# Sixteen token scatters moved from the second phase into the last steps of the first

**Profiler page.** How to read it: one execution, slowest core, us unless ns; L and a number is a source line. 1 busy time by engine, 2 the same in 40 slices (tenths; PEclk the granted TensorE clock), 3 DMA queues, 4 the chain that set the end, 5 groups by cost and what they waited for, 6 DMA issues and landing times.

```text
span 2421.2 us, 40792 instructions
## 1 busy us (share of the span) xinstructions
PE 2274.7 (94%) x13218; PEld 1966.0 (81%) x13218; DVE 1516.6 (63%) x3602; ACT 898.6 (37%) x1943; POOL 1221.2 (50%) x1168
## 2 busy tenths in 40 slices
PE   8999999999999999999999999998889879999886
PEld 6888888888888888888888888886778768888674
DVE  5566655566655776666666676655345335878798
ACT  4333333333333333333333342322434335444444
POOL 1344443444443336555444543455456555677667
PEclk9999999999999999999999999999889889999999
DMA  4212212112211111221111111006433325887886
GB/s 163 70 61 70 79 65 87 67 62 70 79 62 62 44 35 36 70 79 62 62 44 36 39 41 44 28 18 271 168 99 120 99 90 174 275 266 240 286 308 218
DMA packets 112204, 257.22 MB, mean 106 GB/s; under 512 B 21619, under 2 KB 23283, under 8 KB 109057
## 3 DMA queue, kind: packets, MB, share of 16 engines
q1 hardware_dynamic: 83776, 187.35, 22.4%
q0 software_dynamic: 27936, 67.22, 8.5%
q10 hardware_dynamic: 288, 0.04, 0.0%
HBM read 160.36 MB, written 105.26 MB: 110 GB/s over the span
## 4 chain that ended last, share of the span: by engine, by line
PE 77%; DVE 11%; issue 5%; ACT 2%; another core or an unknown queue 2%; DMA 2%; DVEq 1%; POOL 1%; ACTq 0%; SPq 0%; POOLq 0%
PE banks L115 22%; PE banks L117 22%; PE banks L116 22%; PE banks L121 6%; PE banks L755 2%; DVE xc L1111 2%; DVE b_Y L1111 1%; PE banks L492 1%; DVE b_small L1646 1%; DVE b_XL L1108 1%; PE banks L530 1%; DVE b_Y L1108 1%; PE banks L782 1%; DVEq L1611 1%
## 5 line engine op out<-in xcount | busy, mean ns | idle before, releaser
L115 PE MATMUL banks<-W 128*128 128x512 f32 (+1 forms) x2040 | 752.3, 369 | 11.1 <-DVE W L1108 8.3
L117 PE MATMUL banks<-W 128*128 128x512 f32 (+1 forms) x2040 | 718.2, 352 | 0.0
L116 PE MATMUL banks<-W 128*128 128x512 f32 (+1 forms) x2040 | 715.7, 351 | 0.0
L115 PEld LDWEIGHTS banks<-W 128*128 128x128 f32 x2040 | 387.7, 190 | 59.0 <-issue 8.8
L117 PEld LDWEIGHTS banks<-W 128*128 128x128 f32 x2040 | 386.7, 190 | 55.0
L116 PEld LDWEIGHTS banks<-W 128*128 128x128 f32 x2040 | 388.3, 190 | 46.6
L826 ACT ACTIVATE W<-banks 128x512 fp32r<-128x512 f32 x320 | 191.1, 598 | 521.5 <-DVE banks L1108 229.0
L1703 POOL TENSOR_TENSOR W<-S,W 128x512 fp32r<-128x512 f32 (+1 forms) x249 | 322.7, 1323 | 107.4 <-ACT W L826 106.8
L1703 POOL TENSOR_TENSOR X<-X,B 128x1024 f32<-128x1024 f32 x32 | 76.8, 2400 | 490.8 <-DMA X<-in_x 490.8
L826 ACT ACTIVATE W<-S 128x512 fp32r<-128x512 f32 (+1 forms) x256 | 161.7, 653 | 220.5 <-DVE S L1108 213.3
L115 PE MATMUL banks<-W,b_XL 128*128 (+1 forms) x644 | 202.1, 314 | 34.3 <-issue 28.2
(11 more groups left out here) (164 smaller groups left out, 4515.7 us busy)
## 6 DMA issues: line engine op xcount, KB each, us to landing
RG<-ys SPq DMA_DIRECT2D x128, 256.0 KB
XT<-in_xT SPq DMA_DIRECT2D x32, 512.0 KB
X<-in_x SPq DMA_DIRECT2D x32, 512.0 KB, 3.6
x1d<-X SPq DMA_DIRECT2D x64, 256.0 KB
wd<-RG SPq DMA_DIRECT2D x32, 512.0 KB, 3.9
W<-wd SPq DMA_DIRECT2D x16, 1024.0 KB, 13.0
out<-b_Y SPq DMA_DIRECT2D x64, 256.0 KB
zd<-X SPq DMA_DIRECT2D x52, 256.0 KB, 2.0
```

The source lines that it names most:

```text
L115: e.matmul(o, ll, rh, start=start, stop=False, skip_group_check=True)
L116: e.matmul(o, lh, rl, start=False, stop=False, skip_group_check=True)
L117: return e.matmul(o, lh, rh, start=False, stop=stop, skip_group_check=True)
```

**Timings so far.**

| what | number |
|---|---|
| time, median of 3 runs | 2411.08 us |
| profiled execution | 2423.02 us |
| its span | 2421.2 us |
| TensorE (PE) busy | 2274.7 us, 94% |
| VectorE (DVE) busy | 1516.6 us, 63% |
| ScalarE (ACT) busy | 898.6 us, 37% |
| GpSimd (POOL) busy | 1221.2 us, 50% |
| chain that ended last, by engine | PE 77%, DVE 11%, issue 5%, DMA 2%, POOL 1% |
| mean granted TensorE clock | 0.976 |

**Task.**

```python
def step(carry, kvq):                      # attention stand-in, per token
    W, b = carry
    k, v, q = kvq
    g = 2.0 / d_h * (W @ k + b - v)
    W = W - LR * jnp.outer(g, k)
    b = b - LR * g
    return ((W, b), W @ q + b)

x = layernorm(x + attn(x))                 # the scan above, over each sequence
shared = silu(X @ sW1 + sb1) @ sW2 + sb2
activation = sqrt(softplus(X @ routing_W.T + expert_bias))
top_vals, top_idx = top_k(activation, 2)
routed = sum over the 2 chosen experts of top_val * (silu(X @ rW1[e] + rb1[e]) @ rW2[e] + rb2[e])
x = layernorm(x + shared + routed)
```

**Modification.** In the second group, 24 tiles have 48 scatters. Before, step 29 and step 30 of the first phase issue 16 each, and the other 16 stand one by one in steps 2 to 17 of the second phase. After, step 29 and step 30 issue 18 each, and step 31, the last, issues 12. In step 31 one of the 12 stands ahead of the residual (xb), and the other 11 behind it and ahead of o_part of the step's two tiles; in the other steps the order is as before, with the scatters that are left over at the step's end.

```diff
-SCATTERS = [[3] * 10, [8, 8]]
+SCATTERS = [[3] * 10, [9, 9, 6]]
@@ gpsimd_program, the loop over the steps t of the first phase
         next(scattered, None)
         next(scattered, None)
         next(scattered, None)
+        if not more:
+            for _ in scattered:
+                pass
         o_part(t, 0)
         next(scattered, None)
         if more:
```

**Forecast.** The prediction took TensorE to bound both phases, with GpSimd's order holding the two touched stretches. It summed 24 us lost at the transition and 21 us won in the second phase to +3 on 2411.08: 2413 us, 8 in 10 between 2402 and 2424.

**After the run.** The kernel needs nearly the same time, 0.26% more.

The kernel after takes 2415.75 us (median of 25 runs) against 2409.2 us before (median of 26 runs): a ratio of 1.0026, 95% interval 1.0015 to 1.0037, so 6.3 us slower (3.6 to 8.9 us). The forecast was 2413 us, 2402 to 2424.

The account below looks back on a forecast made before the run.

Parts of the forecast that it names:

- The transition, forecast as 24 us lost: Where the phases meet: slot 0 would start near 1728 instead of 1703.6, held by scatters ahead of the last inverse roots.
- the last residual 8 us later: End of first phase: five more scatters ahead of the residual push it back some 8 us, about 4 showing on VectorE.
- the eleven scatters that stand between this residual and the inverse roots of the last two tiles: Step 31: about seven at 3.2 us during loads, four at 1.3 us, 27 us in all; roots begin near 1714.
- 14.5 us until the operand of slot 0: Phase transition: time from the last inverse roots to the split of slot 0's operand, taken over from the trace before.
- slot 0's first product near 1728: Start of second phase: roots near 1714 plus 14.5 us let slot 0 start near 1728, against 1703.6 before.
- The strongest way to faster: Scatters land quicker than 3.2 us after the weights: transition loses 16 us, second phase gains 23.5, 2403.5 us; faster 0.28.
- The second phase, forecast as 21 us won: First 17 steps: 89.8 us with scatters against 66.3 us for the next 17; up to 23.5 us, counted as 21.
- its opening: Both phases: TensorE bounds them, but the two stretches the change touches hang on GpSimd's order; no size given.
- The sum, forecast as +3 us: Whole kernel: 24 us lost less 21 us won on 2411.08, a near balance, written as 2413 us.
- its whole path through the roots: Phase transition: scatters delay the last inverse roots to near 1714, and slot 0 follows 14.5 us after them.

**Why the time came out where it was forecast.**

**The main cause.** The change takes a cost of about 18 us out of the second phase and pays 23.6 us for it where the phases meet, in GpSimd's waits for scatters to land. Twenty scatters of GpSimd now stand where the phases meet (1657 to 1708 us in the trace after), in place of seven before; 16 of them start while the weight chunks and the bias rows come in, until about 1703, and each waits until the second one before it has landed. GpSimd's waits for landings there grew from 10.9 to 29.0 us; the last tiles' inverse roots and the gather of the first slot stand behind them in its program; TensorE had no matmul from 1685 to 1709 us. With six scatters in flight in place of two, and all else as in the kernel after, the waits were gone and the kernel took 2385.97 us on another chip, where the kernel before took 2401.9 us and the kernel after, by its ratio of 1.0026, would take 2408.1 us. That is 22 us less than after and 0.67% less than before, with TensorE's first product of the second phase back from 23.6 to 2.4 us behind the kernel before. So nearly all of the loss at the transition is the landing waits.

**The transition, forecast as 24 us lost: right, and for the reason given.** The prediction put the last residual 8 us later. Measured from a point ahead of the change that both traces share (the common point, GpSimd's power for the second group's weights), it came 8.8 us later (122.4 against 131.2 us). It put the eleven scatters that stand between this residual and the inverse roots of the last two tiles at 27 us; they took 23.9 us (1685.15 to 1709.06), since the last four went 1.27 us apart once the weights had come, as was reckoned, and the others took a little less than assumed (2.7 us apiece in place of 3.2). From the roots it counted 14.5 us until the operand of slot 0, the first 128 tokens of the second phase, was ready; it took 15.2. It put slot 0's first product near 1728; it came at 1724.44, in a trace whose common point lies 2.7 us earlier. From the common point that is 173.0 against 149.4 us: 23.6 us. The strongest way to faster, scatters that land quickly enough to lose only 16 us, was thus not taken: they did go faster after the weights, but too few of them stood there.

**The second phase, forecast as 21 us won: right in direction, less certain in size.** In the two traces the stretch from slot 0's send to slot 17's fell from 89.8 to 65.8 us, 24.0 us, and the next 17 slots took 66 us in both. By times, sixteen repeated scatters put back into the steps 2 to 17 of the kernel after cost 17.7 us (2425.76 against 2408.1 us). The forecast lies between the two. It came from comparing two stretches of one trace, the 17 slots with scatters and the 17 without, and not from a mechanism: its opening, that both stretches hang on GpSimd's order, is borne out where the phases meet; in the second phase 18 us more of GpSimd's work between slots 0 and 17 left the time as it was, as the next paragraph but one tells.

**The sum, forecast as +3 us: it was +6.3 us (3.6 to 8.9).** The prediction's own terms, 24 - 21 on 2411.08, give 2414 and not the 2413 us that it wrote; beside the rest this is nothing. What was off is the size of a small difference between two large terms. A loss of 23.6 us and a gain of 17.7 us give 5.9 us, near the measured 6.3, and by this the gain is the term that was put too high, by about 3 us. Two other runs agree: with six scatters in flight slot 0 starts 2.4 us later than before and the kernel is 15.9 us faster, and with the eleven scatters behind the roots slot 0 starts 17.8 us later and the kernel is level (0.2 us faster), so that some 18 us of gain are left over in either. All of these lean on the one trace before for slot 0's start, and the run with the repeated scatters has only four executions (11 to 34 us over 2408.1 by the ends of its ratio's interval). The traces alone would have said +1.5 us at slot 34 (317.5 against 319.0 us from the common point). So it is likely, but not settled, that the gain was the wrong term, and that the sum came within 3 us is in part luck.

**Why the scatters cost the second phase anything: left open by the prediction, and not GpSimd's time.** The scatters' 0.97 us and the gaps around them look like the cost, as sends and gathers stand behind them in GpSimd's program order. But two small operations of the same length together, put into the same steps of the kernel after, left the time where it was (2405.66 us, against 2408.1 us), with TensorE busy for 61.38 of 61.8 us. With a scatter in their place a step took 5.1 us and not 3.6. So it is something in the scatter other than GpSimd's time, its transfer most likely; that was argued and not shown. TensorE's weight loads waited 17.7 us in that stretch for something that the profile doesn't name, against 0.9 us with the small operations and 5.4 us in the kernel after.

**The place ahead of the last inverse roots.** With the eleven scatters behind the roots and still ahead of the first gathers, the kernel took 2401.75 us, as long as the kernel before (ratio 0.9993). So 6 to 8 us of the loss came from the roots alone. With the roots free, the first gather held slot 0: it still stood behind the same scatters and was issued 160.3 us behind the common point, against 161.8 in the kernel after. The prediction, with its whole path through the roots, did not see that a second path through the gathers was nearly as long, 5.8 us shorter at slot 0.

**What to carry to other kernels.**

Idle time on an engine is a place for extra work only if the work's own waits fit there: a transfer that must land before the next one may start costs its landing time, here about 3 us a scatter beside the large loads against 1.27 us once they were in. The limit of two in flight made nearly all of the loss (21 of 23.6 us at slot 0), so look at what an issue waits for before moving it. And where two terms of 20 us nearly cancel, one profile of each kernel can't give the sum.

**What the runs showed of the hardware.**

- Scatters of 128 single numbers, two in flight, took 5.4 to 6.6 us for every two while the core's DMA engines were full (a share of 0.99 and 405 GB/s between 1659 and 1700 us in the trace after), and went 1.27 us apart without a wait once the loads had come. The Trainium skill says in "DMA: Bandwidth & Descriptors", section "Issuing engines are not separate DMA queues", that transfers issued by different engines run on the same DMA engines and interleave; the trace agrees, as a transfer of a few hundred bytes waits longer while another engine's loads run. With six in flight the scatters went 1.27 us apart in the same traffic too (a share of 1.01 and 420 GB/s), so it was their latency that rose and not their rate that fell.
- Sixteen such scatters, one in a step, cost the second phase about 18 us, although they hardly move any bytes: the DMA share of the stretch is lower with them (0.30) than without (0.40). The Trainium skill gives in "DMA: Bandwidth & Descriptors", section "Specifications", 512 bytes as the smallest transfer for full rate, with a read-modify-write below; no run here shows that step, nor whether it is the reason.
- Where TensorE had been without a matmul for 24 us, its granted clock was 0.50 in the 15 us that followed; in the stretch with scatters between slots 0 and 17 it was 0.87 to 0.90, and 1.00 without them.
